# Aggregation and first layer of a graph network as three products of rounded parts, with filler matmuls

## What was changed

The tokens, the scaled adjacency, the aggregate and `w1` are each split into a high part (rounded to fp32r) and a low part (the rest, in fp32r). Each fp32 product becomes three fp32r products, high by high, high by low and low by high. GpSimd splits the tokens and makes the low part of `w1`; ScalarE rounds the aggregate, `w1` and the adjacency; VectorE subtracts for the low parts of the aggregate and the adjacency. A token buffer is loaded again once GpSimd has split it. VectorE's edge setup moves from ahead of its tile loop into its first four passes, and its statistics run three tiles behind. TensorE gets 12 filler matmuls ahead of the first product, and 3, 4, 3 and 2 of 512 columns ahead of layer 2, of the first normalization and around the scaling by `ladiag` after the LSTM; their results are not read.

```diff
@@ -161,7 +161,13 @@
                 return [only.enter_context(nc.sbuf_tensor(name, shape, dt)) for name, shape, dt in tensors]
 
 
-        H1A, H1B, O = stage(("H1A", [P, TOK], F32), ("H1B", [P, TOK], F32), ("O", [P, TOK], F32))
+        with ExitStack() as first:
+            H1A, H1B = [first.enter_context(nc.sbuf_tensor(name, [P, TOK], F32)) for name in ("H1A", "H1B")]
+            O, = stage(("O", [P, TOK], F32))
+            x_hi, x_lo, ag_hi, ag_lo, aht_hi, aht_lo, w1_hi, w1_lo = stage(
+                ("x_hi", [P, 2, 512], F32R), ("x_lo", [P, 2, 512], F32R), ("ag_hi", [P, 2, 512], F32R),
+                ("ag_lo", [P, 2, 512], F32R), ("aht_hi", [P, NB, N], F32R), ("aht_lo", [P, NB, N], F32R),
+                ("w1_hi", [P, H1], F32R), ("w1_lo", [P, H1], F32R))
         HID = (H1A, H1B)
 
         hl_sum, = stage(("hl_sum", [P, TOK], F32))
...
@@ -352,7 +357,7 @@
 
             def load(t, u, k):
                 if past(t, 2):
-                    sp.wait_ge(s["agg_ready"], t - 1)
+                    sp.wait_ge(s["x_l"], t - 1)
                 src_ap = x_tok[t * PAIR:(t + 1) * PAIR] if isinstance(t, int) else x_tok[bass.ds(t * PAIR, PAIR)]
                 for b in range(PAIR):
                     sp.dma_start(x_r(u)[:, b], src_ap[b].rearrange("(m p) f -> p m f", p=P)).then_inc(s[f"xa{u}"], 16)
@@ -430,6 +435,22 @@
             for h in range(HEADS):
                 pool.dma_start(abd[h * DH:(h + 1) * DH, h:h + 1], a[h].rearrange("(p o) -> p o", o=1))\
                     .then_inc(s["in_a"], 16)
+
+
+            def split_tokens(t):
+                u = t % 2
+                pool.wait_ge(s[f"xa{u}"], 16 * PAIR * (t // 2) + 16 * PAIR)
+                if t >= 2:
+                    pool.wait_ge(s["agg_ready"], t - 1)
+                pool.tensor_copy(x_hi[:, u, :], ring[:, 6 + u, :]).then_inc(s["x_h"], 1)
+                pool.wait_ge(s["x_h"], t + 1)
+                pool.tensor_tensor(x_lo[:, u, :], ring[:, 6 + u, :], x_hi[:, u, :].bitcast(F32),
+                                   ALU.subtract).then_inc(s["x_l"], 1)
+            split_tokens(0)
+            pool.wait_ge(s["w1_h"], 1)
+            pool.tensor_tensor(w1_lo[:, :], w1[:, :], w1_hi[:, :].bitcast(F32), ALU.subtract).then_inc(s["w1_l"], 1)
+            for t in range(1, T):
+                split_tokens(t)
 
 
             def copies(ln, slot_free, ready):
@@ -556,39 +577,52 @@
             dve.wait_ge(s["setup_pe"], 1)
             for m in range(NB):
                 link(dve.scalar_tensor_tensor(aht[:, m, :], aht[:, m, :], dinv[:, m:m + 1], bank[7][:, 0:N],
-                                              ALU.mult, ALU.mult), "aht")
-
-
...
-                for h in range(2):
-                    link(dve.tensor_scalar(mbias[:, m, h, :], adjs[:, m, :], 0.0, NEG, ALU.is_equal, ALU.mult))
...
+                dve.wait_ge(s["aht_h"], m + 1)
+                link(dve.tensor_tensor(aht_lo[:, m, :], aht[:, m, :], aht_hi[:, m, :].bitcast(F32), ALU.subtract), "aht")
+
 
             def stats1(t, u, k):
-                dve.wait_ge(s["h_stored"], t + 1)
-                for j in range(HB):
-                    ins = dve.bn_stats(st1[:, j, cols(t, 6)], HID[j][:, cols(t, W)])
-                ins.then_inc(s["stat1"], 1)
-            over(dve, T, 0, stats1)
+                if inside(t, T):
+                    dve.wait_ge(s["agg_copied"], t + 1)
+                    if past(t, 2):
+                        dve.wait_ge(s["hpre_ready"], t - 1)
+                    dve.tensor_tensor(ag_lo[:, u, :], bank[u][:, :], ag_hi[:, u, :].bitcast(F32), ALU.subtract)\
+                        .then_inc(s["agg_low"], 1)
+                if isinstance(t, int) and t == 0:
+                    dve.wait_ge(s["in_e"], N_E)
+                    dve.wait_ge(s["pool_c"], pool_steps)
+                    for m in range(NB):
+                        for h in range(2):
+                            link(dve.tensor_scalar(mbias[:, m, h, :], adjs[:, m, :], 0.0, NEG, ALU.is_equal, ALU.mult))
...
+                if isinstance(t, int) and t == 3:
+                    for e in range(EB):
+                        link(dve.tensor_scalar(ttr[:, :], keyr[:, :], keyc[:, e:e + 1], None, ALU.is_lt, ALU.add,
...
+                old = older(t, u, k, 3, T)
+                if old:
+                    t3, _, _ = old
+                    dve.wait_ge(s["h_stored"], t3 + 1)
+                    for j in range(HB):
+                        ins = dve.bn_stats(st1[:, j, cols(t3, 6)], HID[j][:, cols(t3, W)])
+                    ins.then_inc(s["stat1"], 1)
+            over(dve, T, 3, stats1)
             dve.wait_ge(s["stat1"], T)
             for j in range(HB):
                 ins = dve.bn_aggr(bn[:, j, 0:2], st1[:, j, :])
@@ -905,7 +939,7 @@
                     act.wait_ge(s["agg_ready"], t + 1)
                     if past(t, 2):
                         act.wait_ge(s["hpre_ready"], t - 1)
-                    act.activation(agg_t(u), bank[u][:, :], ACT.Copy).then_inc(s["agg_copied"], 1)
+                    act.activation(ag_hi[:, u, :], bank[u][:, :], ACT.Copy).then_inc(s["agg_copied"], 1)
                 old = older(t, u, k, 1, T)
                 if old:
                     t1, u1, _ = old
@@ -914,6 +948,11 @@
                         ins = act.activation(HID[j][:, cols(t1, W)], bank[2 + 2 * u1 + j][:, :], ACT.Identity,
                                              bias=col1[:, 0, j:j + 1])
                     ins.then_inc(s["h_stored"], 1)
+            act.wait_ge(s["in_w1"], 16)
+            act.activation(w1_hi[:, :], w1[:, :], ACT.Copy).then_inc(s["w1_h"], 1)
+            for m in range(NB):
+                act.wait_ge(s["dch"], at[f"aht{m}"])
+                act.activation(aht_hi[:, m, :], aht[:, m, :], ACT.Copy).then_inc(s["aht_h"], 1)
             act.wait_ge(s["in_e"], N_E)
             over(act, T, 1, agg)
 
@@ -1120,31 +1159,43 @@
             def mm(o, l, r, first=True, last=True):
                 return pe.matmul(o, l, r, start=first, stop=last)
 
+            def keep_warm(o, count):
+                for _ in range(count):
+                    mm(o.rearrange("p (m n) -> p m n", m=NB), ones[:, :], adjs[:, :, :])
+
+            pe.wait_ge(s["pool_c"], pool_first)
+            for _ in range(12):
+                mm(bank[6][:, 0:P], ones[:, :], ident[:, :])
             pe.wait_ge(s["dch"], at["diag"])
             for m in range(NB):
                 ins = mm(bank[7][:, m * P:(m + 1) * P], ones[:, :], dgs[:, m, :])
             ins.then_inc(s["setup_pe"], 1)
 
             pe.wait_ge(s["dch"], at["aht"])
-            pe.wait_ge(s["in_w1"], 16)
+            pe.wait_ge(s["w1_l"], 1)
 
             def agg(t, u, k):
                 if inside(t, T):
-                    pe.wait_ge(s[f"xa{u}"], 16 * PAIR * k + 16 * PAIR)
+                    pe.wait_ge(s["x_l"], t + 1)
                     if past(t, 2):
                         pe.wait_ge(s["agg_copied"], t - 1)
+                        pe.wait_ge(s["agg_low"], t - 1)
                     for b in range(PAIR):
                         for m in range(NB):
-                            ins = mm(bank[u][:, b * N:(b + 1) * N], x_r(u)[:, b, m, :], aht[:, m, :], m == 0, m == NB - 1)
+                            for j, (xp, ap) in enumerate(((x_hi, aht_hi), (x_hi, aht_lo), (x_lo, aht_hi))):
+                                ins = mm(bank[u][:, b * N:(b + 1) * N],
+                                         xp[:, u, (b * NB + m) * P:(b * NB + m + 1) * P], ap[:, m, :],
+                                         m == 0 and j == 0, m == NB - 1 and j == 2)
                     ins.then_inc(s["agg_ready"], 1)
                 old = older(t, u, k, 1, T)
                 if old:
                     t1, u1, _ = old
-                    pe.wait_ge(s["agg_copied"], t1 + 1)
+                    pe.wait_ge(s["agg_low"], t1 + 1)
                     if past(t1, 2):
                         pe.wait_ge(s["h_stored"], t1 - 1)
                     for j in range(HB):
-                        ins = mm(bank[2 + 2 * u1 + j][:, :], w1[:, j * P:(j + 1) * P], agg_t(u1))
+                        for i, (wp, gp) in enumerate(((w1_hi, ag_hi), (w1_hi, ag_lo), (w1_lo, ag_hi))):
+                            ins = mm(bank[2 + 2 * u1 + j][:, :], wp[:, j * P:(j + 1) * P], gp[:, u1, :], i == 0, i == 2)
                     ins.then_inc(s["hpre_ready"], 1)
             over(pe, T, 1, agg)
             pe.wait_ge(s["dch"], at["perm"])
@@ -1157,6 +1208,8 @@
                                  e == 0, e == EB - 1)
             ins.then_inc(s["setup_pe"], 1)
 
+            pe.wait_ge(s["h_stored"], T)
+            keep_warm(bank[5][:, :], 3)
             pe.wait_ge(s["in_w2"], 48)
 
             def layer2(t, u, k):
@@ -1191,6 +1244,7 @@
                             pe.wait_ge(s["lg" + r], t1 - 3)
                         mm(bank[4 + u1][:, :], mean1[:, :], sq_r(u1)).then_inc(s["var" + r], 1)
                 over(pe, T, 1, body, 8, unroll=4)
```

(44 more changed lines are left out.)

## The program it belongs to

```python
A_norm = A + jnp.eye(n, dtype=A.dtype)
deg = jnp.sum(A_norm, axis=0) + jnp.sum(A_norm, axis=1) - jnp.diagonal(A_norm)
dinv = jax.lax.rsqrt(deg)
A_hat = A_norm * dinv[:, None] * dinv[None, :]
agg = jnp.einsum('nm,bmd->bnd', A_hat, features)
x = agg.reshape(-1, d)
h = jax.nn.relu(_batchnorm(x @ W1.T + b1, g1, be1))
out = h @ W2.T + b2
out = _batchnorm(out, g2, be2)
```

## Baseline

| what | value |
| --- | --- |
| time, median of 3 | 919.87 us (917.03 to 920.99) |
| profiled execution, its time / its span | 917.32 us / 915.5 us |
| busy in the span: PE, DVE, ACT, POOL | 90%, 73%, 69%, 19% |
| 11 to 68 us (aggregation, layer 1): PE, DVE, ACT, POOL busy | 57.00, 24.45, 28.53, 0.00 us of 57 |
| granted clock, 11 to 68 us / 75 to 109 us (layer 2) / 109 to 124 us | 1.00 / 0.93 / 0.89 |
| token loads: KB of one, median from issue to landing | 128 KB, 2.2 us |
| ScalarE's copy of the aggregate, mean of one | 597 ns |
| GpSimd, CAST 128x512 f32 to fp32r, mean of one | 964 ns |

### Profiler output for the unedited kernel

One profiled execution on the slowest core, in us unless ns is written; L12 is line 12 of the kernel. 1 busy time (PEld: TensorE's weight loads), 2 busy tenths in 40 slices (PEclk: granted clock), 3 DMA queues, 4 the chain that ended last, 5 costly groups with the idle time before them and its releaser, 6 DMA issues.

```text
span 915.5 us, 17225 instructions
## 1 busy us (share of the span) xinstructions
PE 825.4 (90%) x4880; PEld 635.1 (69%) x4880; DVE 670.2 (73%) x1663; ACT 633.3 (69%) x1454; POOL 175.2 (19%) x242
## 2 busy tenths in 40 slices
PE   5998798988999899999992969999999988997996
PEld 4664235987778789997782326666666643997995
DVE  5338786777698978877669948888888866556674
ACT  2555686555798877877562859999999978442576
POOL 1000001110000201000018134455544410112110
PEclk9998999999999999999996989999999999998999
DMA  3252001000000000000000036566555500000022
GB/s 104 71 177 91 0 0 47 1 0 0 24 1 1 23 1 1 1 1 0 1 1 0 0 87 136 127 138 138 121 120 120 122 1 0 1 0 1 24 76 87
DMA packets 37793, 42.20 MB, mean 46 GB/s; under 512 B 5360, under 2 KB 23920, under 8 KB 37232
## 3 DMA queue, kind: packets, MB, share of 16 engines
q1 hardware_dynamic: 36320, 41.17, 17.9%
q10 hardware_dynamic: 1296, 0.42, 0.3%
q0 software_dynamic: 128, 0.00, 0.0%
HBM read 12.21 MB, written 4.19 MB: 18 GB/s over the span
## 4 chain that ended last, share of the span: by engine, by line
PE 55%; ACT 17%; DVE 16%; issue 10%; SPq 1%; ACTq 1%; DMA 1%; DVEq 0%
PE bank L1121 54%; ACT ring L1029 8%; DVE ring L679 2%; ACT hl_hi L966 2%; DVE ring L754 2%; DVE ring L714 1%; DVE hl_lo L724 1%; ACT y_hi L986 1%; DVE hl_hi L722 1%; ACT spl L1062 1%; ACT att_out L1045 1%; SPq L390 1%; PE bank L1347 1%; DVE ring L702 1%; ACT ring L947 1%
## 5 line engine op out<-in xcount | busy, mean ns | idle before, releaser
L1009 ACT ACTIVATE ring<-bank,bl 128x512 f32<-128x512 f32 (+1 forms) x252 | 153.9, 654 | 56.3 <-PE bank L1121 55.6
L1029 ACT ACTIVATE ring<-ring,den 128x256 f32<-128x256 f32 x256 | 127.4, 502 | 15.5 <-DVE den L754 15.3
L754 DVE CUSTOM_DVE_ANT_0 ring<-bank,mbias 128x256 f32<-128x256 f32 x256 | 96.4, 420 | 27.9 <-PE bank L1121 27.8
L1121 PE MATMUL bank<-hl_hi,w_hi 128*128 128x512 f32 (+1 forms) x252 | 93.1, 369 | 3.8 <-DVE hl_lo L724 3.8
L440 POOL COPY ring<-X 128x512 f32 (+1 forms) x48 | 31.5, 658 | 322.0 <-PE bank L1121 196.6
L1121 PE MATMUL bank<-hl_lo,w_hi 128*128 128x512 f32 (+1 forms) x252 | 92.8, 368 | 0.0
L1121 PE MATMUL bank<-hl_hi,w_lo 128*128 128x512 f32 (+1 forms) x252 | 92.7, 368 | 0.0
L1347 PE MATMUL bank<-ident,ring 128*128 128x128 f32 x512 | 78.2, 275 | 4.6 <-DVE pts L772 1.8
L489 POOL CAST stk<-spl 32x1024 fp32r<-32x1024 f32 x64 | 66.1, 1033 | 80.0 <-DVE spl L790 70.1
L1121 PE MATMUL bank<-stk 128*128 128x256 f32 x256 | 71.4, 361 | 8.5 <-DVE den L754 6.3
L1121 PEld LDWEIGHTS bank<-stk 128*128 128x128 f32 x256 | 40.5, 189 | 38.0 <-DVE den L754 21.3
(11 more groups left out here) (213 smaller groups left out, 2133.8 us busy)
## 6 DMA issues: line engine op xcount, KB each, us to landing
stk<-spl SPq DMA_DIRECT2D x192, 128.0 KB, 2.4
ring<-in_x_tok SPq DMA_DIRECT2D x32, 128.0 KB, 2.2
X<-in_x_feat SPq DMA_DIRECT2D x4, 1024.0 KB, 9.0
out_x<-ring SPq DMA_DIRECT2D x32, 128.0 KB, 1.8
ring<-in_wih_t SPq DMA_DIRECT2D x4, 256.0 KB, 2.7
ring<-in_whh_t SPq DMA_DIRECT2D x4, 256.0 KB, 3.0
adjs<-in_adj SPq DMA_DIRECT2D x1, 256.0 KB, 2.8
adjt<-in_adj_t SPq DMA_DIRECT2D x1, 256.0 KB, 3.2
```

Source lines behind the costliest of these rows:

```text
L754: ins = dve.tensor_tensor_reduce(pr(j0)[:, h * N:(h + 1) * N], bank[3 + j0 % 2][:, h * N:(h + 1) * N], mbias[:, r, h, :], -1.0, -NEG, ALU. ...
L1009: act.activation(ring[:, 2 * gate + u, 0:width], bank[2 * gate + u][:, 0:width], ACT.Tanh if gate == 2 else ACT.Sigmoid, bias=bl[:, p - 1, ...
L1029: ins = act.activation(pr(j0)[:, h * N:(h + 1) * N], pr(j0)[:, h * N:(h + 1) * N], ACT.Exp, scale=-1.0, bias=den[:, j0, h:h + 1], accum_ou ...
L1121: return pe.matmul(o, l, r, start=first, stop=last)
```

## Timing with the edit

New time over old: 0.9974, so close to no change.

The kernel after takes 917.36 us (median of 20 runs, 912.23 to 921.62), the kernel before 919.62 us (median of 20). The ratio is 0.9974, with a 95% interval from 0.9961 to 0.9986: about 2.3 us faster, where 12.9 us were forecast. In the profiled executions the spans are 915.8 us after and 915.5 us before: the profiled execution of before (917.32 us) is among its fastest, so the two traces are compared stage by stage, not by their ends.

A forecast was written before the change was run, and what follows sets the result against it. TensorE was taken to bound the aggregation with the first linear layer (57.55 us). From 919.9 us, 10.7 for that stage and 3 for fillers were taken off, giving about 906.5; predicted 907 us, range 901 to 913.

The forecast's parts named there:

- Its edge setup fits into the first tiles.: Aggregation with the first linear layer: VectorE's edge setup was claimed to fit into the first tiles, with no time charged.
- Splitting the adjacency and the weights ahead of the first tile costs 1.3 us.: Ahead of the first aggregation tile: these splits give back about 1.3 us of the 12 us gained.
- 2.85 us a tile.: Aggregation with the first linear layer: expected time per tile after the change, 45.6 us in all, 12 us less.
- GpSimd was priced at 2.5 us a tile: Token splits in the aggregation: 0.96 us for rounding, about 1.48 us for subtraction, just under TensorE's time.
- the danger that was named: Aggregation: GpSimd, slowed beside VectorE, needs 4.0 us a tile; stage 65 us, end near 928 us; slower-outcome chance 0.03.
- The stage gains 10.7 us.: Aggregation with the first linear layer: 12 us less from faster tiles, about 1.3 us given back by splitting ahead.
- The fillers bring 3 us: 2 ahead of layer 2, 1 at the first normalization, 0 after the LSTM.: Filler matmuls in TensorE's idle time: 2 us back by layer 2, 1 at first normalization, 0 ahead of the second.
- The reading behind the 2 us: Start of layer 2: 32 matmuls in 15.02 us against eight later in 3.69, read as granted clock 0.93 against 1.00.

## Afterwards

### Why the prediction was wrong

Forecast were 907 us in a range of 901 to 913; measured were 917.36 us, 2.3 us below the kernel before. The direction was right, the size was not. The main cause: GpSimd's new splits hold up VectorE's edge setup, and the change had put that setup between the low parts of the aggregate (what is left of it after rounding), for which TensorE waits, in the first tiles. With the splits of 14 of the 16 tiles left out and the setup where it was, the kernel took 909.11 us; with all splits and the setup thinned to two instructions a tile, 908.21 us. Either of the two alone gives back 8 to 9 us.

- *"Its edge setup fits into the first tiles."* This is the step that failed. The prediction gave the setup no cost at all; before, beside an idle GpSimd, it had taken 7.4 us, and that would nearly have fitted: with the 14 splits left out it took 7.3 us, and TensorE waited 0.74 us. ScalarE's rounding of the seventh tile's aggregate began at 43.06 us; with the 14 splits left out it began at 35.28 us. The Trainium skill ("SBUF — State Buffer", Who interferes with whom) has the rule: VectorE and GpSimd share a pair of ports as an exclusive lock, which a copy, cast or tensor_scalar takes in its two-port mode, and for which an instruction with two SBUF inputs contends with a GpSimd instruction that reads SBUF. The trace agrees: a cast of two columns took 1.14 us in place of 0.17 and ended 0.03 us after GpSimd's instruction, while the subtraction that has one input in PSUM stayed at 0.69 us. Which mode an instruction ran in the trace does not show.
- *Splitting the adjacency and the weights ahead of the first tile costs 1.3 us.* The first product came 4.15 us later (14.93 against 10.78 us). The splitting itself was mis-sized little: from the end of the last instruction that scales the adjacency to the first product it is 1.0 us more. The other 3 us are the same holding: GpSimd splits its first tiles while VectorE makes the adjacency. With GpSimd's split alone added to the kernel before, the first product came 2.7 us late and the kernel took 921.7 us, 2.3 us more than before.
- *2.85 us a tile.* Right in the steady state: 2.82 us. GpSimd was priced at 2.5 us a tile and took 1.92 us, so the danger that was named, a GpSimd slower than TensorE, was the wrong one: GpSimd did not run late, it made VectorE late.
- *The stage gains 10.7 us.* By the traces the batch norm's square root, which ends the stage, came at 75.62 us against 72.18: 3.4 us lost, 14.1 us from the forecast. With the setup thinned to two instructions a tile it came at 67.33 us, 4.9 us gained. So some 8.3 us of the miss are the stall in the first tiles. Most of the rest is the start, 2.9 us later than the 1.3 us that were allowed for, and the aggregation of the first two tiles at the low clock, which no term of the sum had: with the setup thinned its 24 products took 5.28 us, where 0.12 us each makes 2.9. The medians miss their forecast by only 10.4 us, in part since the profiled execution of before was 2.3 us under its median; where in the kernel those 2.3 us lie is not known.
- *The fillers bring 3 us: 2 ahead of layer 2, 1 at the first normalization, 0 after the LSTM.* About right in sum, in part by luck. Without any filler the kernel took 921.17 us, 3.8 us more. Those ahead of layer 2 and of the first normalization brought 1.4 us each. For those after the LSTM the trace shows about 0.5 us next to them; more than that is not shown. The 12 at the start brought nothing. The reading behind the 2 us, 32 matmuls in 15.02 us against eight in 3.69, is no ratio of clocks: four times 3.69 is 14.8 us, and eight of the 32 are products of 256 columns, not 512. The granted clock of 0.93 stands in the table of the stages.
- The sum itself, 919.9 less 10.7 less 3, is 906.2 us and not 906.5; this decides nothing.
- Between the first L1 product and the scaling after the LSTM the trace after is 1.6 us longer (350.2 against 348.6 us). It shows a granted clock of 0.79 from 314 to 322 us, in the LSTM, where the trace before shows 1.00. With the setup in one block ahead of the loop, the same LSTM code shows 1.00 there, and the stretch still takes 349.8 us. What brings that dip on was not tested, and it is not put down to the change.

### What to carry to other kernels

Work moved to an idle GpSimd is not free for VectorE: before moving it, list VectorE's copies, casts, tensor_scalars and two-input SBUF instructions that will run beside it, and price each as if it had to wait for the GpSimd instruction it meets. Setup that shares a queue with a per-tile step on the path should be dealt out in pieces smaller than that engine's slack per tile (here two short instructions a tile), not in blocks. And a long stall of the matrix engine can be paid twice, once as the wait and once as the low clock after it: here that followed the waits of 4.28 and 5.22 us, and not those of 0.57 to 0.92 us.

### What the runs showed that was not expected

- The length of a held VectorE instruction does not follow its size: 128x2 casts took 0.17 us when free and up to 1.22 us beside GpSimd.
- In these traces the instruction that starts second waits, on either engine. In the kernel after, a VectorE tensor_scalar that began 0.08 us ahead of a GpSimd cast kept its 0.35 us, and the cast took 0.74 us in place of 0.61.
- GpSimd rounds 128x512 fp32 to fp32r in 0.63 us on the average here and subtracts in 1.30 us; in the LSTM of the kernel before the same forms took 0.96 and 1.48 us.
- Twelve fp32 filler matmuls that ended at 6.5 us did nothing for products that began at 14.93 us: a single 1.2 us burst lay between, and the first tile ran at 0.21 us a product with the fillers and without.
